# Perceiver layer on one core: the products of linear attention with the values on other 64x64 tiles, two chunks in other banks, another order of small VectorE operations

**Trace summary.** How to read it: one execution, slowest core, us unless ns; L and a number is a source line. 1 busy time by engine, 2 the same in 40 slices (tenths; PEclk the granted TensorE clock), 3 DMA queues, 4 the chain that set the end, 5 groups by cost and what they waited for, 6 DMA issues and landing times. The chain is left out here.

```text
span 640.7 us, 17797 instructions
## 1 busy us (share of the span) xinstructions
PE 532.3 (83%) x6238; PEld 476.6 (74%) x6239; DVE 394.2 (62%) x1223; ACT 344.8 (54%) x642; POOL 124.8 (19%) x210
## 2 busy tenths in 40 slices
PE   3768899898989999999999998989898774107995
PEld 3756788888887888888888787888888664106995
DVE  2546667676677777776767676767657444503764
ACT  1434555757575665657575757575755444002552
POOL 4011011111111111111111112111102000271444
PEclk9879999999999999999999999999999888556999
DMA  8510000000000000000000000096000000023330
GB/s 226 164 41 10 2 9 3 10 4 6 8 0 8 0 8 0 8 0 8 0 8 0 8 0 8 0 243 224 2 2 3 1 1 2 16 101 97 94 80 10
DMA packets 25919, 22.68 MB, mean 35 GB/s; under 512 B 4038, under 2 KB 22001, under 8 KB 25888
## 3 DMA queue, kind: packets, MB, share of 16 engines
q1 hardware_dynamic: 22352, 18.43, 10.1%
q0 software_dynamic: 1808, 3.82, 2.1%
q10 hardware_dynamic: 1728, 0.01, 0.1%
HBM read 15.94 MB, written 6.84 MB: 36 GB/s over the span
## 5 line engine op out<-in xcount | busy, mean ns | idle before, releaser
L507 PE MATMUL bank<-lat_t,attn_weights 128*128 128x128 f32 x512 | 72.0, 286 | 19.6 <-DVE t_lo L1006 17.7
L507 PEld LDWEIGHTS bank<-lat_t,attn_weights 128*128 128x128 f32 x512 | 65.3, 200 | 24.2 <-DVE t_lo L1006 21.6
L787 ACT ACTIVATE v_x<-bank 128x512 f32<-128x512 f32 x64 | 37.7, 588 | 79.1 <-PE bank L531 78.8
L559 PE MATMUL bank<-h_t,attn_weights 128*128 128x128 f32 x512 | 70.2, 281 | 3.9 <-DVE h_t L1000 3.1
L559 PEld LDWEIGHTS bank<-h_t,attn_weights 128*128 128x128 f32 x512 | 63.1, 194 | 6.0 <-issue 3.6
L1013 DVE SCALAR_TENSOR_TENSOR qk_t<-bank,phi_exp 128x512 f32<-128x512 f32 x64 | 44.1, 689 | 34.3 <-ACT phi_exp L829 34.3
L798 ACT ACTIVATE t_hi<-bank 128x512 fp32r<-128x512 f32 x64 | 38.1, 595 | 50.1 <-PE bank L507 50.0
L1006 DVE TENSOR_TENSOR t_lo<-bank,t_hi 128x512 fp32r<-128x512 f32 x64 | 44.1, 689 | 18.8 <-ACT t_hi L798 18.2
L1022 DVE TENSOR_SCALAR clipped<-bank 128x512 f32<-128x512 f32 x64 | 43.9, 686 | 18.1 <-PE bank L495 18.0
L819 ACT ACTIVATE probs<-clipped 128x512 f32<-128x512 f32 x64 | 40.2, 627 | 24.1 <-DVE clipped L1022 22.8
L825 ACT ACTIVATE neg_relu<-bank 128x512 f32<-128x512 f32 x64 | 38.2, 597 | 22.4 <-PE bank L559 22.3
(11 more groups left out here) (192 smaller groups left out, 1248.3 us busy)
## 6 DMA issues: line engine op xcount, KB each, us to landing
slots_dram<-empty_record SPq DMA_DIRECT2D x1, 3084.0 KB, 15.4
ctx_in<-in_ctx_dram SPq DMA_DIRECT2D x16, 128.0 KB, 2.1
e_w<-in_L_ffn_w_dram SPq DMA_DIRECT2D x1, 2048.0 KB, 21.3
attn_weights<-slots_dram SPq DMA_DIRECT2D x24, 64.5 KB, 2.0
o_l<-slots_dram SPq DMA_DIRECT2D x24, 64.0 KB, 1.8
state<-in_x_dram SPq DMA_DIRECT2D x1, 960.0 KB, 10.7
e_w<-in_L_xattn_Wq_dram SPq DMA_DIRECT2D x1, 512.0 KB, 5.7
e_w<-in_L_xattn_Wkv_dram SPq DMA_DIRECT2D x1, 512.0 KB, 7.3
```

The lines of the kernel that those rows point to most:

```text
L507: last = mm(bank[:, m * P:(m + 1) * P], absorbed[:, 4 * k + m, :], lat_t[:], start=True, stop=True)
L559: last = mm(bank[:, m * P:(m + 1) * P], w[:, c * P:(c + 1) * P], h_t[:], start=True, stop=True)
```

**Old kernel.**

| what | value |
|---|---|
| median of 3 runs | 646.64 us (644.55 to 646.91) |
| the profiled execution's own time, and its span | 642.5 us, 640.7 us |
| busy, share of the span | TensorE 532.3 us (83%), VectorE 394.2 us (62%), ScalarE 344.8 us (54%) |
| TensorE busy from 52 to 515 us | 429.5 of 463 us, granted clock 0.99 to 1.00 of full speed |
| one step of the loop (first z_in transpose to the next) | 237.90 to 268.29 us, 30.39 us |
| in this step, VectorE ends h_z, z_r | 238.79 us, 249.54 us |
| in this step, TensorE ends the last qk product | 251.2 us |
| ScalarE idle from 246.5 to 251.4 us | about 0.6 us |

**Task.**

```python
x = x + xattn(layernorm(x), ctx)   # 16 heads of 64: softmax(clip(q k^T / 8)) v, then Wo
x = x + attn(layernorm(x))         # causal linear attention and a feed-forward block, as below
x = x + moe(layernorm(x))          # top-1 of 8 experts, 128 -> 512 -> 128

def attn(x):
    h = ln(x, g1, beta1)
    q, k, v = phi((h @ wq) @ proj), phi((h @ wk) @ proj), h @ wv    # phi = elu + 1, per head
    # per sequence and head, over tokens t:  kv += k_t v_t ; ksum += k_t
    #   out_t = (q_t kv) / (q_t ksum + 1e-6)
    x = x + out @ wo
    return x + gelu(ln(x, g2, beta2) @ w1 + b1) @ w2 + b2
```

**Change tried.** Three things change. The values' product of linear attention (`l_av`) no longer uses the two diagonal 64x64 tiles of TensorE alone: for odd heads the rows of the two sequences are swapped, so that an even and an odd head together use all four; heads are dealt to the banks by parity (7, 7 and 2 instead of 6, 5 and 5), and the three banks are waited for ahead of the first product. `lat` moves from bank 0 to bank 3 and `ctx` from bank 1 to bank 7, which also changes which chunk a `t` product follows in its bank. On VectorE the row statistics are cut into single operations that are placed between others; in the last part of the step `in_normalise` now stands behind the addition `x_add`, and `r_normalise` behind `l_phi(2)`.

```diff
-    for n, chunk in enumerate(["lat", ("t", 0), ("t", 1), "ctx", ("t", 2), ("t", 3), ("S", 0, 0), ("V", 0, 0),
+    for n, chunk in enumerate([("t", 0), ("t", 1), ("t", 2), ("t", 3), ("S", 0, 0), ("V", 0, 0),
                                ("V", 0, 1), ("S", 0, 1), ("S", 1, 0), ("V", 1, 0), ("S", 1, 1), ("V", 1, 1)]):
         rota.add(n % 2, XF, chunk)
...
+    for n, (stage, chunk) in enumerate([(XF, "lat"), (LF, "h")] + [(LF, ("qk", k)) for k in range(4)]
+                                       + [(LF, ("A", 0)), (LF, ("A", 1)), (LF, ("v", 0)), (LF, ("v", 1))]):
+        rota.add(3 + n % 2, stage, chunk)
...
+    for stage, chunk in ((FD, "w2"), (XF, "ctx"), (FD, "zr"), (FD, "gate"), (FU, "h"), (FU, "w1")):
+        rota.add(7, stage, chunk)
...
             def l_av(g):
-                for q, (h0, h1) in enumerate(HEADS):
-                    bank, filled = chunk(LB, ("heads", q), g)
...
+                banks = [chunk(LB, ("heads", q), g) for q in range(3)]
+                in_sbuf(LF, [("A", 0), ("A", 1), ("v", 0), ("v", 1)], g)
+                waits_alone()
+
+                def head(h, q, slot):
+                    for b in range(BG):
+                        tok = slice(b * NL, (b + 1) * NL)
+                        rows = slice((b ^ h % 2) * NL, ((b ^ h % 2) + 1) * NL)
+                        last = mm(banks[q][0][tok, slot * (DH + 1):(slot + 1) * (DH + 1)],
+                                  a_t[rows, h % 2, h // 2, :], v_l[rows, h, :], start=True, stop=True)
+                    return last
...
+                pe.wait_ge(even_head_done, g + 1)
+                waits_alone()
+                head(H - 1, 2, 1).then_inc(banks[2][1], 1)
...
             def step(xf, xb, lf, lb, f, gi):          # VectorE
...
                 on(xf, x_t_low, 0)
+                on(f, f_add)
+                on(f, f_state)
                 on(lf, l_phi, 0)
-                on(f, f_finish)
+                on(f, r_stats)
                 on(xf, x_t_low, 1)
+                on(f, r_aggregate)
                 on(lf, l_phi, 1)
-                on(f, r_normalise)
+                on(f, r_variance)
                 on(xf, x_t_low, 2)
                 on(lf, l_phi, 2)
+                on(f, r_normalise)
                 on(xf, x_t_low, 3)
                 on(f, r_turned)
+                on(lb, l_add)
                 on(lf, l_phi, 3)
-                on(lb, l_finish)
+                on(lb, l_stats)
                 on(xf, x_clip, 0, 0)
+                on(lb, l_aggregate)
                 on(f, r_logits)
-                on(lb, l_normalise)
+                on(lb, l_variance)
...
+                on(lb, l_normalise)
                 on(xb, divide_heads, XB, 2, o_x, of_x)
                 on(xf, x_clip, 0, 1)
                 on(lb, affine_out, FU, "h", f_t, 6)
                 on(gi, in_stats)
                 on(xf, x_clip, 1, 0)
+                on(gi, in_aggregate)
+                on(gi, in_variance)
+                on(xb, x_add)
                 on(gi, in_normalise)
-                on(xb, x_finish)
+                on(xb, x_stats)
                 on(xf, x_clip, 1, 1)
+                on(xb, x_aggregate)
+                on(xb, x_variance)
                 on(xb, x_normalise)
```

More of the change, by code:

```diff
@@ L127, in perceiver_layer @@
     ctx_v = ctx.rearrange("(g b) s d -> g s b d", b=BG)
-    rota = Rota({**{n: 2 for n in range(7)}, 7: 3})
+    rota = Rota({0: 2, 1: 2, 2: 5, 3: 2, 4: 2, 5: 2, 6: 2, 7: 0})
+    RAW_BANK, RAW_BEFORE = (0, 1, 2, 3, 4, 5, 6, 2), (0, 0, 0, 0, 0, 0, 0, 2)
     XF, XB, LF, LB, FU, FD = (Stage(rota, lag) for lag in (0, 1, 2, 3, 3, 4))
-    for n, chunk in enumerate(["lat", ("t", 0), ("t", 1), "ctx", ("t", 2), ("t", 3), ("S", 0, 0), ("V", 0, 0),
+    for n, chunk in enumerate([("t", 0), ("t", 1), ("t", 2), ("t", 3), ("S", 0, 0), ("V", 0, 0),
                                ("V", 0, 1), ("S", 0, 1), ("S", 1, 0), ("V", 1, 0), ("S", 1, 1), ("V", 1, 1)]):
         rota.add(n % 2, XF, chunk)
-    for n, chunk in enumerate(["h"] + [("qk", k) for k in range(4)] + [("A", 0), ("A", 1), ("v", 0), ("v", 1)]):
-        rota.add(3 + n % 2, LF, chunk)
+    for n, (stage, chunk) in enumerate([(XF, "lat"), (LF, "h")] + [(LF, ("qk", k)) for k in range(4)]
+                                       + [(LF, ("A", 0)), (LF, ("A", 1)), (LF, ("v", 0)), (LF, ("v", 1))]):
+        rota.add(3 + n % 2, stage, chunk)
     for stage in (LB, XB):
@@ L140, in perceiver_layer @@
             rota.add((2, 5, 6)[n % 3], stage, chunk)
-    for stage, chunks in ((FD, ("w2", "zr", "gate")), (FU, ("h", "w1"))):
-        for chunk in chunks:
-            rota.add(7, stage, chunk)
+    for stage, chunk in ((FD, "w2"), (XF, "ctx"), (FD, "zr"), (FD, "gate"), (FU, "h"), (FU, "w1")):
+        rota.add(7, stage, chunk)
     R = Banks(7, 1, ["rank"], rota.after()[7])
@@ L146, in perceiver_layer @@
               {**rota.after(), **R.after(1)})
-    HEADS = ((0, 6), (6, 11), (11, 16))
+    X_HEADS = (slice(0, 6), slice(6, 11), slice(11, 16))
     es = ExitStack()
@@ L192, in perceiver_layer @@
         h_t = sb("h_t", [P, P])
-        h_hi, h_lo = (sb(f"h_{part}", [P, P], F32R) for part in ("hi", "lo"))
+        h_hi, h_lo = (sb(f"h_{part}", [P, P + NL], F32R) for part in ("hi", "lo"))
         qk_t = sb("qk_t", [P, 16, P])
@@ L266, in perceiver_layer @@
         rstd_z = sb("rstd_z", [P, 1])
-        den_l = sb("den_l", [P, 3, 6])
-        rden_x, rden_l = sb("rden_x", [P, 3, 6]), sb("rden_l", [P, 3, 6])
+        den_l = sb("den_l", [P, 3, 7])
+        rden_x, rden_l = sb("rden_x", [P, 3, 6]), sb("rden_l", [P, 3, 7])
         ps = [es.enter_context(nc.psum_tensor(f"bank{n}", [P, 512], F32)) for n in range(8)]
@@ L304, in perceiver_layer @@
         h_z_ready = sem("h_z_ready")
+        even_head_done = sem("even_head_done")
         f_z_ready = sem("f_z_ready")
@@ L420, in turn_raw @@
             def turn_raw(n):
+                bank = RAW_BANK[n]
+                if RAW_BEFORE[n]:
+                    pe.wait_ge(bank_drained[bank], RAW_BEFORE[n])
                 for m in range(4):
                     c = 4 * (n % 2) + m
-                    last = nc.tensor.transpose(ps[n][:, m * P:(m + 1) * P],
+                    last = nc.tensor.transpose(ps[bank][:, m * P:(m + 1) * P],
                                                raw[RAW[n // 2]][:, c * P:(c + 1) * P], ident[:])
-                last.then_inc(bank_filled[n], 1)
+                last.then_inc(bank_filled[bank], 1)
             def absorb(k):
@@ L436, in project @@
             def project(n):
-                pe.wait_ge(bank_drained[n], 1)
+                bank = RAW_BANK[n]
+                pe.wait_ge(bank_drained[bank], RAW_BEFORE[n] + 1)
                 for m in range(4):
-                    last = mm(ps[n][:, m * P:(m + 1) * P], raw_t[RAW[n // 2]][:, 4 * (n % 2) + m, :],
+                    last = mm(ps[bank][:, m * P:(m + 1) * P], raw_t[RAW[n // 2]][:, 4 * (n % 2) + m, :],
                               proj2[:], start=True, stop=True)
-                last.then_inc(bank_filled[n], 1)
+                last.then_inc(bank_filled[bank], 1)
             def turn_gate():
[L444 to L447, removed]
+                pe.wait_ge(bank_drained[2], 4)
+                nc.tensor.transpose(ps[2][:, 0:NE], gate_in[:], ident[0:NE, 0:NE])
+                nc.tensor.transpose(ps[2][:, NE:NE + 4 * NE], b1_in[:], ident[0:4 * NE, 0:4 * NE])\
+                  .then_inc(bank_filled[2], 1)
             pe.wait_ge(consts_ready, 2)
@@ L523, in x_pv @@
             def x_pv(g):
-                for q, (h0, h1) in enumerate(HEADS):
+                for q, heads in enumerate(X_HEADS):
+                    h0, h1 = heads.start, heads.stop
                     bank, filled = chunk(XB, ("heads", q), g)
@@ L565, in l_values @@
                 pe.wait_ge(h_split, g + 1)
-                split_product(bank, (h_hi[:], h_lo[:]),
-                              [part[:, 1, c * 512:(c + 1) * 512] for part in (wv_hi, wv_lo)]).then_inc(filled, 1)
+                tokens = slice(c * NL, c * NL + P)
+                split_product(bank, (h_hi[:, tokens], h_lo[:, tokens]),
+                              [part[:, 1, :].rearrange("p (k two e) -> p two k e", two=2, e=DH)[:, c]
+                               for part in (wv_hi, wv_lo)]).then_inc(filled, 1)
             def l_scores(g):
@@ L575, in l_scores @@
                             rows = slice(par * DH, (par + 1) * DH)
-                            tok = slice((b ^ par) * NL, ((b ^ par) + 1) * NL)
-                            last = mm(bank[tok, c * NL:(c + 1) * NL], k_t[rows, c, tok], q_t[rows, c, tok],
+                            tok = slice(b * NL, (b + 1) * NL)
+                            out_rows = slice((b ^ par) * NL, ((b ^ par) + 1) * NL)
+                            last = mm(bank[out_rows, c * NL:(c + 1) * NL], k_t[rows, c, tok], q_t[rows, c, tok],
                                       start=True, stop=True)
@@ L582, in l_av @@
             def l_av(g):
```

(138 more changed lines are left out.)

**Forecast.** TensorE was taken to set the pace, 30.39 us a step. Against 2.8 us won, waits for h_z, h_t and z_r left 0.3 to 1 us lost in about 14 full steps, 4 to 14 us: 653 us, range 636 to 664.

**After the run.** The edit cost 3.5% of the run time.

The changed kernel took 667.53 us (median of 4 runs, 663.86 to 672.51) against 645.6 us before: ratio 1.0348, 95% interval 1.0262 to 1.0435. It is slower by about 22 us. The four runs lie in two pairs, at 664 and at 671 us, so a difference taken from their median is uncertain by some 4 us. The profiled execution took 664.79 us with a span of 662.9 us.

The account below looks back on a forecast made before the run.

Parts of the forecast that it names:

- Three things come off TensorE's path, 2.8 us a step: TensorE's loop step: shorter values' product saves about 0.9 us, clip wait 0.72 us and t(2) wait 1.18 us go.
- The chain from the output product to h_z gets longer by 1.1 us: VectorE's step end: z_in (about 0.9 us) and the 0.68 us clip delay h_z from 238.8 to about 239.9 us.
- TensorE waits 1.5 us for h_z and 1.4 us for h_t: Ahead of qk(0): TensorE, done with the values, waits 1.5 us; after two seven-head divisions, another 1.4 us.
- z_r, behind l_phi(2), comes 0.8 to 1.2 us too late: After the last qk product: z_r comes at about 251.8 to 252.2 us, where TensorE wants it at 251.0.
- The sum, 0.3 to 1 us lost in each step: Net of savings and waits over about 14 full steps: 4 to 14 us lost.
- 0.2 us are won at the last qk product: Balance within a step at the last qk product, before the z_r wait: perhaps 0.2 us won.
- The filling steps and the rest stay: Outside the about 14 full steps: filling steps and everything else keep their time, no change.

**Why the prediction was wrong on the size, and right on the direction.**

The prediction was slower, 653 us with a range of 636 to 664; the kernel took 667.53 us, against 645.6 us before.

The names in short: h_z and z_r are normalised rows that VectorE makes and TensorE transposes, h_z for linear attention and z_r for the gate; h_t is the transposed h_z with gain and offset, which the qk products read (the first is qk(0)); z_in are the normalised inputs of the next pair; t_lo is the part of a t product that VectorE makes in reading it out of its bank; l_phi applies phi to a qk product; the output product is that with Wo.

The main cause of the measured outcome is the new order of VectorE's operations. With that order alone put back to the old one, and the four tiles and the banks kept, the kernel took 633.56 us: 34 us less than the changed kernel, and 1.8% less than the kernel before, which took 644.52 us in the same set of runs. The order costs in two ways: TensorE waits for what VectorE makes later, and behind these waits its granted clock falls to half in some steps.

- *Three things come off TensorE's path, 2.8 us a step.* Right. The values' product fell from 2.09 to 1.26 us (0.8 of the 0.9 us forecast), and the waits of 0.72 us for the clip and 1.18 us for t_lo went. With VectorE's old order they showed as a step of 29.34 instead of 30.4 us; most of the rest went into the waits of 1.09 us for h_t and 0.35 us for h_z that took their place.
- *The chain from the output product to h_z gets longer by 1.1 us, because z_in and the clip stand in it.* Right, 0.9 us: from the addition to the end of h_z it took 3.75 instead of 2.86 us. Before, VectorE had normalised z_in while it waited for the output product; now it waited 3.32 us idle and did it afterwards. With this last part of the step alone put back the kernel took 647.56 us, 20 us less.
- *TensorE waits 1.5 us for h_z and 1.4 us for h_t.* Somewhat too much: 0.66 and 1.10 us, with 0.35 us more ahead of the values' product that the trace puts down to issue.
- *z_r, behind l_phi(2), comes 0.8 to 1.2 us too late.* Right: 1.05 us in the step read. The kernel with only the last part put back kept this wait, the one with the whole old order has none; between them lie 14 us, and a step of 30.4 against 29.34 us.
- *The sum, 0.3 to 1 us lost in each step.* The size came out, in part by luck: a step in which the clock stays up took 31.2 instead of 30.4 us. But by the forecast's own terms (2.8 us won; 1.5, 1.4 and 0.8 to 1.2 us lost) a step loses 0.9 to 1.3 us, and where it says that 0.2 us are won at the last qk product, its terms give 0.1 us lost. Two misses then offset each other. In a step at full clock TensorE's idle time rose by 1.2 us (1.99 to 3.17), less than the 1.8 to 2.2 us that the forecast waits add up to; and its busy time fell by 0.34 us (28.42 to 28.08) and not by the 0.9 us of the shorter product.
- *The filling steps and the rest stay.* This is the step that failed. The sum priced the waits at their own length, and had no term for TensorE's clock. In the kernel before, with waits of 0.72 and 1.18 us that lie 9 us apart, the granted clock stayed at full speed in every full step; it fell once, in the last step, from 509 us, behind waits of 0.91 us for h_z and 1.72 us for h_t. The change crowds 0.35, 0.66 and 1.10 us into the 5 us ahead of qk(0), and in five of the steps from 119 to 503 us the granted clock fell to 0.50 right after them; the eight passes behind qk(0) took 1.91 us instead of 1.06, and the step took at least 1.6 us more. (A sixth fall, from 62 us, left its step as long as with the clock up, 27.57 and 27.54 us.) With eight products whose results are thrown away put into the waits for h_z and h_t the clock stayed up, each full step took about 31.3 us and the kernel 654.45 us. So the term that was left out is 13 us by these medians, and 9.6 us in the loops of the two profiled executions. That 654.45 us is close to the forecast of 653 owes something to the offset above. The filling and draining steps did not stay either: with the clock up, the first two and the last step between starts of h_t took 3.7 us longer than before.

The two halves of the change do not add. Without the new order it is worth -11.0 us (633.56 - 644.52); the new order alone on the kernel before costs 11.3 us (655.79 - 644.52), together 0.3 us. Measured together: about 22 us. At full clock a step shows a part of this: the order costs 0.66 us with two tiles (31.09 against 30.43) and 1.9 us with four (31.24 against 29.34). On two tiles and the old banks there was a wait of 1.18 us for t_lo to lose: it went when the new order brought waits of 0.61 us for h_t and 0.94 us for z_r, and the product of 2.09 us covered the later h_z. With four tiles and the new banks the wait for t_lo is gone in either order, so the new waits come on top, 3.16 us in a step against 1.44 us with the old order; and the clock comes on top of that. The four tiles and the banks were not run apart, so what each of them brings is read from the rows alone.

The Trainium skill, page "TensorE: Matmul & The Clock Gate", section "What's actually happening", says that the slow clock is the default and that activity releases it, with two levels only. The rows agree: 1.00 and 0.50 are the levels (a window between them holds a change), the fall came behind waits, and products put into two of the waits prevented it.

**What to carry to other kernels.**

Ahead of an operation on which an engine waits for another engine, leave the work that is ready (here z_in, 0.9 us, which had room in a wait of 3.3 us); moved behind it, it lies on the chain to the next product. Before making a product shorter, look at what it covered: of the 2.7 us that left TensorE's path, 1.1 us became a shorter step even with the old order, because the chain to h_z and h_t was not short enough for more. And a forecast of new waits on TensorE needs a line for its clock: several waits close together can cost more than their own length, in slower products after them (13 us here), and products whose results are thrown away, put in the waits, show which it is.

**What the runs showed of the hardware.**

- The same 64 passes of 64x65 took 2.09 us when they alternated between two diagonal tiles and 1.26 us when they went round all four, 33 and 20 ns for each pass. The Trainium skill, page "TensorEngine Tiling (Array Packing)", section "Key Properties", says that different tiles load weights and multiply in parallel; the two durations agree.
- In the five steps from 119 to 503 us the clock fell with no single wait longer than 1.24 us ahead of it, and in four of them no longer than 1.10 us. It did so in some steps only, though the full steps had nearly the same waits: 31.2 us next to 32.9 us. In the kernel with VectorE's old order, with waits of 0.35 us for h_z and 1.09 us for h_t but none for z_r, it did not fall in the profiled execution between 60 and 470 us; in the kernel with only the last part of the order put back, which has the 1.05 us for z_r besides, it fell in three steps of the loop and cost the two full ones 1.6 us each. Waits of 0.61, 0.66 and 0.94 us spread over a step (the new order on two tiles) brought no fall. Which of the waits tips it was not settled: filling those for h_z and h_t kept it up with that for z_r still there.
